# Cross-attention turns: reordered attended values and scores, a reduction for the best score, key differences in PSUM

**Profiler page.** One profiled execution on the slowest core, in us unless ns is written; L12 is line 12 of the kernel. 1 busy time (PEld: TensorE's weight loads), 2 busy tenths in 40 slices (PEclk: granted clock), 3 DMA queues, 4 the chain that ended last, 5 costly groups with the idle time before them and its releaser, 6 DMA issues.

```text
span 1123.0 us, 22562 instructions
## 1 busy us (share of the span) xinstructions
PE 1063.9 (95%) x7032; PEld 923.4 (82%) x7032; DVE 865.3 (77%) x2622; ACT 684.2 (61%) x1285; POOL 749.6 (67%) x811
## 2 busy tenths in 40 slices
PE   4899999999999999999999978888899999999997
PEld 4799999998999999999999866666678787877885
DVE  3788878887777887888777868988777777677776
ACT  3566666666666666666665645555666566656654
POOL 5778877887777887788777623453366566556664
PEclk8999999999999999999999989999999999999999
DMA  8400010010001000000000011212133333333432
GB/s 243 119 1 1 1 30 1 1 30 3 1 1 29 1 1 1 29 1 2 1 1 2 24 34 31 55 30 55 59 98 118 129 116 123 115 119 108 130 112 74
DMA packets 44587, 57.06 MB, mean 51 GB/s; under 512 B 6904, under 2 KB 21184, under 8 KB 44480
## 3 DMA queue, kind: packets, MB, share of 16 engines
q1 hardware_dynamic: 44480, 55.74, 16.8%
HBM read 46.80 MB, written 2.62 MB: 44 GB/s over the span
## 4 chain that ended last, share of the span: by engine, by line
PE 85%; DVE 8%; ACT 2%; POOL 2%; issue 2%; DMA 1%; SPq 0%; DVEq 0%; POOLq 0%; ACTq 0%
PE bank L1823 16%; PE bank L1647 15%; PE bank L1649 14%; PE bank L1648 14%; PE bank L1642 5%; PE bank L1810 4%; PE bank L1796 4%; PE bank L1844 2%; PE bank L1788 2%; DVE hmax L1425 1%; PE bank L1869 1%; POOL gated L896 1%; PE bank L1882 1%; PE bank L1718 1%; PE bank L1865 1%
## 5 line engine op out<-in xcount | busy, mean ns | idle before, releaser
L896 POOL TENSOR_TENSOR gated<-silu,spread 128x512 f32<-128x512 f32 x128 | 165.0, 1291 | 122.7 <-ACT silu L1155 91.7
L746 POOL TENSOR_TENSOR y_lo<-y,y_hi 128x512 fp32r<-128x512 f32 x96 | 122.5, 1276 | 128.5 <-ACT y_hi L954 128.5
L1823 PE MATMUL bank<-w,hid 128*128 128x128 f32 x1536 | 189.3, 277 | 1.2 <-DVE hid L1218 0.6
L1823 PEld LDWEIGHTS bank<-w,hid 128*128 128x128 f32 x1536 | 181.3, 194 | 2.4 <-DVE hid L1218 1.2
L961 ACT ACTIVATE leaky<-bank 128x512 f32<-128x512 f32 x192 | 114.8, 598 | 96.7 <-PE bank L1649 89.4
L1553 DVE TENSOR_TENSOR eh_lo<-bank,eh_hi 128x512 fp32r<-128x512 f32 x136 | 93.5, 687 | 64.8 <-ACT eh_hi L1145 64.2
L1218 DVE TENSOR_TENSOR hid<-bank,leaky 128x512 f32<-128x512 f32 x192 | 129.9, 679 | 3.1 <-ACT leaky L961 2.6
L1145 ACT ACTIVATE eh_hi<-bank 128x512 fp32r<-128x512 f32 x136 | 81.3, 598 | 73.5 <-DVE bank L1598 71.5
L952 ACT ACTIVATE y<-bank,ln_cols 128x512 f32<-128x512 f32 x96 | 75.2, 783 | 78.1 <-PE bank L1642 76.7
L1647 PE MATMUL bank<-y_hi,w_hi 128*128 128x512 f32 x240 | 103.7, 432 | 8.2 <-POOL y_lo L746 4.3
L1155 ACT ACTIVATE silu<-bank 128x512 f32<-128x512 f32 x136 | 81.1, 596 | 39.1 <-PE bank L1649 37.3
(11 more groups left out here) (261 smaller groups left out, 3018.3 us busy)
## 6 DMA issues: line engine op xcount, KB each, us to landing
spread<-comb_rows SPq DMA_DIRECT2D x256, 128.0 KB, 2.9
q_stack<-qp_hi SPq DMA_DIRECT2D x64, 64.0 KB, 2.0
q_stack<-qp_lo SPq DMA_DIRECT2D x32, 64.0 KB, 2.0
out_x<-final SPq DMA_DIRECT2D x7, 256.0 KB, 3.2
w_in<-in_L_attn_w SPq DMA_DIRECT2D x6, 256.0 KB, 2.6
w<-in_L_attn_w SPq DMA_DIRECT2D x6, 256.0 KB, 3.4
X<-in_x SPq DMA_DIRECT2D x3, 256.0 KB, 3.8
ctx_rows<-in_ctx SPq DMA_DIRECT2D x1, 512.0 KB, 11.1
```

Source lines behind the costliest of these rows:

```text
L746: pool.tensor_tensor(lo[:], y[:], hi[:].bitcast(F32), ALU.subtract).then_inc(s_lo, 1)
L896: pool.tensor_tensor(gated[:, at, :], silu[:, at, :], spread[:, p % SPREADS, :], ALU.mult).then_inc(mx["gated"], 1)
L1823: ins = pe.matmul(res_ps[:, t, :], hid[:, c, t * P:(t + 1) * P], w_2[par(n3)][:, c, :], start=(c == 0), stop=(c == FC - 1))
```

**Timings so far.**

| what | value |
|---|---|
| time, median of 3 runs | 1124.37 us |
| the profiled execution's own time | 1124.7 us |
| its span | 1123.0 us |
| granted TensorE clock, mean | 0.991 of full speed |
| busy: TensorE (PE) | 1063.9 us, 95% |
| busy: VectorE (DVE) | 865.3 us, 77% |
| busy: ScalarE (ACT) | 684.2 us, 61% |
| busy: GpSimd (POOL) | 749.6 us, 67% |
| chain of waits that ended last: share of PE, DVE, ACT | 85%, 8%, 2% |

**Reference program.**

```python
def _L0_xattn_ref(q, kv, Wq, Wkv, Wc):
    qp = jnp.einsum('bld,ed->ble', q, Wq)
    scores = jnp.einsum('bld,bmd->blm', qp, kv)
    idx = jnp.argmax(scores, axis=-1)
    mem = jnp.take_along_axis(kv, idx[..., None], axis=1)
    mkv = jnp.einsum('bld,ed->ble', mem, Wkv)
    mk, mv = jnp.split(mkv, 2, axis=-1)
    qh = qp.reshape(b, l, h, dh).transpose(0, 2, 1, 3)      # 16 heads of 8
    logits = jnp.einsum('bhld,bmd->bhlm', qh, mk) * scale
    attn = jax.nn.softmax(logits, axis=-1)
    out = jnp.einsum('bhlm,bmd->bhld', attn, mv)
    out = out.transpose(0, 2, 1, 3).reshape(b, l, d)
    return jnp.einsum('bld,ed->ble', out, Wc)
...
x = _layernorm(x + _L0_xattn_ref(x, ctx_1024, ...), axis=-1)
```

**Modification.**

- The projection of group i-2: its attended values are transposed ahead of the logits of pairs 6 and 7 of group i-1 and projected behind them, ahead of the first value burst (`weighted(n1, 0)`); before, both came behind that burst. ScalarE copies them out between its exponentials 5 and 6.
- The second value burst (`weighted(n2, 1)`) comes behind the transposed maxima and the first four logits; before, it came ahead of the scores of group i. The scores of group i now come ahead of it.
- The best score is found by one reduction in place of four MAX8; the seven other columns of `best` are cleared once.
- The copy of the head maxima to columns 32 to 47 is made by ScalarE, not VectorE.
- The difference of the keys lies in PSUM, not SBUF, and their low part is made from it by two `scalar_tensor_tensor` in place of a sum and a subtraction.
- The loop of the cross-attention turns is written out.

```diff
 def cross_turns(eng, turn):
-    turns(eng, turn, GROUPS, XLAG, XWARM, XBODY, XROUNDS, first=1)
+    for n in range(1, GROUPS + XLAG):
+        turn(At(n, end=GROUPS))
...
+        def kdif_ps(i):
+            return bank[:, in_bank(i), 320:320 + GB * CTX].rearrange("p (b c) -> p b c", b=GB)
...
+                    pool.memset(best[:], 0.0).then_inc(cx["clear"], 1)
...
# cross_act
-                if (i - 2).real and not is_group(i - 2, last_group):
-                    cross_sums_out(i - 2, 1)
                 n = i - 1
+                if n.real:
+                    act.wait_ge(cx["hmax"], n.done(GT))
+                    act.activation(hmax[:, :, HLOW:HLOW + XH], hmax[:, :, 0:XH], ACT.Copy).then_inc(cx["hmax2"], 1)
                 if n.real:
                     act.wait_ge(cx["hmaxt"], n.done())
                     act.activation(hmax_t[:], bank[:, 1, :], ACT.Copy).then_inc(cx["hmaxhi"], 1)
+                if (i - 2).real and not is_group(i - 2, last_group):
+                    cross_sums_out(i - 2, 1)
                 if n.real:
                     for p in range(XPAIRS):
                         act.wait_ge(cx["lt"], n.done(XPAIRS, p + 1))
                         if (n - 1).real:
-                            act.wait_ge(cx["pv"], (n - 1).done(2))
+                            act.wait_ge(cx["pv"], (n - 1).done(2, p // SIDE + 1))
                         act.activation(prob_t[p % PROBS][:], bank[:, 2 + p % 4, :], ACT.Exp).then_inc(cx["exp"], 1)
+                        if p == 5 and n.off > 0 and not routes_first(i):
+                            cross_xo_out(n - 1)
...
-                if (i - 2).real and not routes_first(i) and not is_group(i - 2, last_group):
-                    cross_xo_out(i - 2)
...
# cross_find
-                for t in range(GT):
-                    ins = dve.max(best[:, t, :], score_ps(i)[:, t, :])
-                ins.then_inc(cx["best"], 1)
+                dve.tensor_reduce(best[:, :, 0], score_ps(i), AX.X, ALU.max).then_inc(cx["best"], 1)
...
# cross_chosen, cross_keys_values
-                    ins = dve.scalar_tensor_tensor(kdif[:, b, :], krep_ps(i)[:, b, :], kbar[:, 0, b:b + 1], used[:, b, :],
+                    ins = dve.scalar_tensor_tensor(kdif_ps(i)[:, b, :], krep_ps(i)[:, b, :], kbar[:, 0, b:b + 1], used[:, b, :],
                                                    ALU.subtract, ALU.mult)
...
-                dve.tensor_tensor(kcnt[:], kdif[:], mean, ALU.add)
-                dve.tensor_tensor(key_parts[:], kdif[:], mean, ALU.add).then_inc(cx["key"], 1)
+                dve.tensor_tensor(key_parts[:], kdif_ps(i), mean, ALU.add).then_inc(cx["key"], 1)
                 dve.wait_ge(cx["key"], i.done(KEY_STEPS, 5))
                 low = slice(2 * QROWS, P)
-                dve.tensor_tensor(key_parts[low], kcnt[low], key_parts[low].bitcast(F32), ALU.subtract).then_inc(cx["key"], 1)
+                for b in range(GB):
+                    ins = dve.scalar_tensor_tensor(key_parts[low, b, :], kdif_ps(i)[low, b, :], kbar[low, 1, b:b + 1],
+                                                   key_parts[low, b, :].bitcast(F32), ALU.add, ALU.subtract)
+                ins.then_inc(cx["key"], 1)
...
# cross_dve
-                    dve.wait_ge(cx["hmax"], n1.done(GT))
-                    dve.tensor_copy(hmax[:, :, HLOW:HLOW + XH], hmax[:, :, 0:XH]).then_inc(cx["hmax2"], 1)
...
# cross_pe
-                        pe.wait_ge(cx["key"], n1.done(KEY_STEPS, 4))
+                        pe.wait_ge(cx["key"], n1.done(KEY_STEPS))
                     cross_turn_rows(i)
...
                     log_max(n1, 3)
-                if n2.real and not is_group(n2, last_group):
-                    weighted(n2, 1)
                 if i.real:
                     cross_scores(i)
...
                     for p in range(4):
                         logits_t(n1, p, 0)
                     if n2.real:
-                        turn_sums(n2, 1)
+                        weighted(n2, 1)
                     for p in range(4):
                         logits_t(n1, p, 1)
+                    if n2.real:
+                        turn_sums(n2, 1)
...
                 if i.real:
                     cross_memory(i)
+                if n2.real and n1.real and not routes_first(i):
+                    turn_xo(n2)
                 if n1.real:
                     for p in range(6, XPAIRS):
                         logits_t(n1, p, 0)
                         logits_t(n1, p, 1)
+                if n2.real and n1.real and not routes_first(i):
+                    cross_project(n2)
+                if n1.real:
                     weighted(n1, 0)
...
-                elif n2.real and not is_group(n2, last_group):
-                    turn_xo(n2)
-                    if is_group(i, last_group):
-
-                        pe.wait_ge(cx["key"], i.done(KEY_STEPS, 4))
-                        expert_in(first_group, 0)
-
-                    if n1.real:
-                        pe.wait_ge(cx["hmaxs"], n1.done())
-                    cross_project(n2)
+                if is_group(i, last_group):
+                    pe.wait_ge(cx["key"], i.done(KEY_STEPS))
+                    expert_in(first_group, 0)
```

More of the change, by code:

```diff
@@ L67 @@
 XLAG = 2
-XBODY = 2
-XWARM = 3
-XROUNDS = (GROUPS - 1 - XWARM) // XBODY
 EXPERTS, INNER, TOP, EGROUPS, TOP_GROUPS = 32, 64, 8, 8, 4
@@ L237, in decoder_kernel @@
         kbar = soon("kbar", [P, 2, GB])
-        kdif = soon("kdif", [P, GB, CTX])
+        soon("space2g", [P, GB, CTX])
         key_parts = soon("key_parts", [P, GB, CTX], F32R)
@@ L388, in decoder_kernel @@
         cx = {n: sem("cx_" + n) for n in (
-            "sum", "raw", "mv", "ve", "cen", "xa", "t", "xat", "qp", "qpt", "ctxg", "keep", "score", "best", "at",
+            "clear", "sum", "raw", "mv", "ve", "cen", "xa", "t", "xat", "qp", "qpt", "ctxg", "keep", "score", "best", "at",
             "hot", "kv", "cnt", "used", "key", "qphi", "qplo", "keys", "vals", "zero", "log", "hmax", "hmax2", "hmaxt",
@@ L1261, in cross_find @@
                 scored = fixed(dve, i.done())
-                dve.wait_ge(x_first, 16)
+                dve.wait_ge(cx["clear"], 1)
                 dve.wait_ge(cx["score"], scored)
-                for t in range(GT):
-                    ins = dve.max(best[:, t, :], score_ps(i)[:, t, :])
-                ins.then_inc(cx["best"], 1)
+                dve.tensor_reduce(best[:, :, 0], score_ps(i), AX.X, ALU.max).then_inc(cx["best"], 1)
                 found = fixed(dve, i.done())
```

**Outcome.** The kernel now needs 0.71% less time.

| | before | after |
|---|---|---|
| time, median of 12 runs | 1124.34 us | 1116.28 us |
| lowest and highest | 1119.93, 1125.81 us | 1113.07, 1119.12 us |
| ratio, 95% interval | | 0.9929, 0.9913 to 0.9945 |
| profiled execution: time, span | 1124.7, 1123.0 us | 1113.22, 1111.1 us |

The change is faster by 8.06 us. The two profiled spans differ by 11.9 us; of that, 4.5 us arose before the first turn of the stage (TensorE began turn 1 at 653.72 us in place of 658.26), where the trace of before ran at a granted clock of 0.81 for 18 us and that of after at 1.00. The stage itself, from there to the first expert product, took 144.44 us before and 137.01 after, 7.43 us less.

A forecast was written before the change was run, and what follows sets the result against it. TensorE's order of work was taken as the bound: 9.1 and about 3 us go, 3.5 and 1 come, giving 7.6; following one turn gave 9. It took 8.5 us off: 1116 us, range 1111 to 1122.

The forecast's parts named there:

- TensorE's order of work sets the time: Steady cross-attention turn of 18.43 us: TensorE busy 15.67, VectorE 16.11; TensorE's short waits on other engines are the possible gain.
- The 4.1 us of the projection vanish: Projection: logits 6 and 7 between it and its transposes remove the stage's 4.1 us wait for attended values leaving PSUM.
- Half of the 4.0 us for head maxima goes: Next head maxima: the residual leaves VectorE before them, taking perhaps half of the stage's 4.0 us wait, counted as 2.0.
- The burst between the transposes and the low part saves 3.0 us: Side one's value burst, about 1 us, after the transposed maxima removes the stage's 3.0 us wait for their low part.
- New wait for queries of 0.5 us a turn, 3.5 us in all: Next scores run right behind the queries, copied on ScalarE in 0.60 us: new wait about 0.5 us a turn, 3.5 total.
- The wait for copied maxima becomes 0.6 us a turn, 1 us more in all: Transposes of the maxima: with the burst gone from there, the wait becomes about 0.6 us a turn, 1 us more total.
- The wait for keys stays at 7.7 us: Memory products: the keys' chain and TensorE's work behind those products shorten about equally, leaving the stage's wait at 7.7 us.
- About 3 us more, as a matmul behind a wait starts with the pipe empty: TensorE over the stage: about 3 us more saved, estimated at 0.2 us for each of some fourteen waits that go.
- The turn comes out at 17.1 us: One turn followed start by start: 17.1 us against 18.43, giving 9 us off the stage.
- straight code fetched late: Seven written-out turns: late fetch makes query and maxima waits 1.5 us each, turn 1 us longer, about 1130 us; slower: 0.06.

**Why the prediction was right, and where it was not.**

The forecast was 1116 us, the time 1116.28. The main mechanism was right: the projection moved between other products no longer makes TensorE wait, and the residual comes to VectorE early enough. That the sum came so close is partly luck. The turns 3 to 6 got 8.88 us shorter, where the forecast's 17.1 us a turn would have given about 5.3, and the turn behind the last group got 3.01 us longer, which the forecast did not have.

The main cause. The gain comes from the projection's new place together with VectorE's shorter key chain. With the projection alone put back the steady turn took 18.06 us, with VectorE's old work alone put back 17.37, with the whole change 16.42, and before it 18.4. In the whole kernel the change took off 8.06 us; with the projection put back 1122.84 us are left (a ratio of 0.9982 to the kernel before), with VectorE's old work put back 1124.33 (1.001). The projection used to stand at the end of a turn, where TensorE waited 0.78 us for ScalarE's copy of the attended values; and VectorE, which owes the residual before it may reduce the next head maxima, got the projection late, so the next turn began with a wait for maxima. Moved ahead of the burst, both go. But then TensorE reaches the end of the turn earlier and waits for keys: 1.70 us with the old VectorE operations, 0.69 with the new ones. In the steady turn each half alone is worth 0.3 us (VectorE's work) and 1.05 us (the order), each with the turns written out, and both together 2.0. In the whole kernel the two rank the other way: VectorE's work without the new order took 1119.51 us, 4.4 us less than before: by its trace turns 1 and 2 are shorter too, and no middle turn is long. The new order without VectorE's work gained nothing: it lengthens the last two turns by 2.6 us, and where the rest of its gain went stays open.

- "TensorE's order of work sets the time": only in part. VectorE was the busier engine of the turn before (16.11 us against 15.67), and with its old work put back the new order gained nothing in the kernel's time.
- "The 4.1 us of the projection vanish": right, 0.1 us is left.
- "Half of the 4.0 us for head maxima goes": too careful. 0.3 us is left. The old order with the new VectorE work waited 6.6 us there, and the new order with the old VectorE work 0.3, so this wait hung on how early the residual comes and not on VectorE's load.
- "The burst between the transposes and the low part saves 3.0 us": the wait did go to 0.5 us, but this step failed as a gain. Moving the burst only exchanged waits: with the projection put back the burst's place is worth 0.04 us a steady turn (beside the new projection it was not tried there). A block of 1.0 us covers one wait where it stands and uncovers another where it stood.
- "New wait for queries of 0.5 us a turn, 3.5 us in all": mis-sized. It was 0.22 us a turn, 1.5 us in all.
- "The wait for copied maxima becomes 0.6 us a turn, 1 us more in all": in the steady turns it was 0.38, in the turn behind the last group 1.90. In all 4.6 us against 3.2, so the total is close by way of that one turn.
- "The wait for keys stays at 7.7 us": 8.2 measured. The reason holds in the steady turns: TensorE's work behind the memory products and VectorE's chain both got about 1.1 us shorter, and the wait went from 0.8 or 0.9 us to 0.69. The total is close only because the wait ahead of the turn behind the last group grew from 0.42 to 1.85 us.
- "About 3 us more, as a matmul behind a wait starts with the pipe empty" (an estimate of 0.2 us for each of fourteen waits): of about the right size. TensorE's busy time for the 124 products of a steady turn fell from 15.67 to 15.13 us, 0.54 us a turn, and with the projection put back it was 15.58.
- "The turn comes out at 17.1 us": it was 16.42, 0.7 us better, as the wait for maxima went whole and the new wait for queries was smaller. Of the 8.88 us of turns 3 to 6, 1.1 us is the one turn of 19.50 us, which the forecast did not price.
- The step that was missing: the turn behind the last group was priced like the others, and it is not like them. It has no scores or queries between its maxima products and its transposes, so the burst was all that covered VectorE's last reduction. Without it TensorE waited 1.90 us in place of 0.85, and in the six us behind the wait the granted clock was 0.50 to 0.55, mostly the level of 1.2 GHz; the turn took 18.14 us against 15.13. With the burst put back in that turn alone the clock stayed at 1.00, the turn took 15.01 us and the kernel 1113.33. About 1.1 us of the loss is the longer wait and about 2 us the clock: with the projection at its old place the same 1.90 us wait left the clock at 1.00, and the turn took 16.07 us.
- The rival that the forecast named, straight code fetched late, did not show: the new waits behind queries and maxima were 0.22 and 0.38 us a steady turn, not 1.5 each. With the loop put back four turns were 0.6 us longer together, and the time 1115.0 us was not to be told from the change's own.

The 8.06 us of the medians and the 7.43 us of the stage agree within what the clock draws leave open: runs of the changed kernel lay between 1113 us at a mean granted clock of 0.993 and 1119 us at 0.987.

**What to carry to other kernels.**

When an engine is given something to do while it waits, follow the producer of the next wait as well. Here the projection's place paid twice, since VectorE, which TensorE waits for next, was itself waiting for the projection; and it paid in full only with the chain of work behind the following wait, that for keys, shortened by as much.

A block of work that covers a wait uncovers another where it stood. Price a move in the first and last turns of a pipeline apart, where the neighbours of the block are missing, and look at the granted clock there: a gap that grew from 0.85 to 1.90 us cost 3 us, two of them by the clock. Nor is the steady turn the kernel: the half of this change that gained 0.3 us a steady turn gained 4.4 us in all, and the half that gained 1.05 us gained nothing.

**What the runs showed of the hardware.**

VectorE's small operations with two inputs in SBUF, and its copy from SBUF to SBUF, took 2.4 to 6 times as long when they began behind a GpSimd instruction that was still at work, and ended within 0.2 us of it. In the kernel before, with GpSimd busy and then idle (the second fence is of the last two turns):

```profile
728.62 1.17 POOL L767 TENSOR_TENSOR xa<-xsum,xrstd 128x512 f32<-128x512 f32 x1
728.93 1.01 DVE L1333 TENSOR_TENSOR key_parts<-kcnt,key_parts 64x128 fp32r<-64x128 f32 x1
...
738.14 1.27 POOL L781 TENSOR_TENSOR qp_lo<-qp_t,qp_hi 128x512 fp32r<-128x512 f32 x1
738.19 1.27 DVE L1460 COPY hmax<-hmax 128x64 f32<-128x64 f32 x1
```

```profile
784.46 0.29 DVE L1329 TENSOR_TENSOR kcnt<-kdif,kbar 128x128 f32<-128x128 f32 x1
...
784.99 0.29 DVE L1333 TENSOR_TENSOR key_parts<-kcnt,key_parts 64x128 fp32r<-64x128 f32 x1
...
793.80 0.20 DVE L1460 COPY hmax<-hmax 128x64 f32<-128x64 f32 x1
```

The subtraction took 1.01 us and 0.29, the copy 1.27 and 0.20. Order matters: the sum into `key_parts` between them, with the same two kinds of input, began 0.01 us ahead of GpSimd's instruction (at 728.61 us) and took its usual 0.28 us. With the difference in PSUM the two operations in the subtraction's place took 0.50 us together although GpSimd was at work beside them. The chain from the first sum to the low part took 1.96 us before; 0.82 us before in the turn of the last group, where GpSimd was idle; and 0.82 us after. So the 1.1 us that the key chain lost is the wait for GpSimd, and hardly the number of operations. The Trainium skill, SBUF — State Buffer, section "Who interferes with whom", says that a VectorE instruction with two SBUF inputs contends with a GpSimd instruction that reads SBUF. Its section "SBUF: two separate sides" says that whichever of the two starts first keeps the shared ports for the whole instruction, and the other fully blocks. The trace agrees: the subtraction began 0.31 us behind GpSimd's instruction and ended 0.15 us behind it. The copy has one input only, and it too began 0.05 us behind a GpSimd instruction and ended 0.05 us behind it.

The clock: in the turn behind the last group TensorE waited 1.85 us, worked for 3.5 us, waited 0.31 us, worked for 0.7 us and waited 1.90 us; behind that the granted clock was 0.50, and it was back at 1.00 from about 785.3 us on. The length of one wait does not tell the fall. The same 1.90 us, with the same 0.31 us ahead of it but 0.77 us in place of the 1.85, left the clock at 1.00; so did the 1.85 us with 0.90 us behind it. With the loop put back the clock was at 0.50 already from 780.5 us on, 1.5 us behind the end of the 1.85 us wait and ahead of the next one. And the same program in the same place can go either way. The wait between turns 1 and 2 is 2.93 us in the trace of the changed kernel and 2.94 us in that of the kernel which writes the keys first only in a later turn; the eight products behind it took 2.08 us in the one and 1.22 us in the other. These are single traces. The Trainium skill, TensorE: Matmul & The Clock Gate, section "What's actually happening", has the low clock as the state of rest and activity as what lifts it; that agrees, as the falls above came in or soon behind waits and the clock came back amid dense work.

What stays open: why the kernel before showed one turn of 19.50 us in its loop, when the loop put back into the changed kernel showed none. Part of it is the 1.27 us copy above, which fell on GpSimd's work in that turn and took 0.43 and 0.42 us in its neighbours; and ahead of that the third group of maxima products had waited 1.25 us for VectorE, in place of 0.53. What made VectorE late there was not tried.
